# Attention with a separate prologue and a rehearsed order of filler

### Which function is being tuned?

```python
# x: (8, 4096, 1024) f32; 16 heads of 64; feed-forward of 3072 with int weights * 1/127
xn = layernorm(x)
q, k, v = xn @ Wq.T + bq, xn @ Wk.T + bk, xn @ Wv.T + bv        # split into heads
q, k = rope(q), rope(k)
scores = where(causal, q @ k.T / sqrt(64), -inf)
attn = exp(scores - max) / (sum(exp(scores - max)) + 1e-8)
s = (attn @ v) @ Wo.T + bo
h = silu(xn @ wg.T) * (xn @ wu.T)
g = silu(h @ wd.T)
out = x + s * g
```

### What does the change do?

- A prologue computes layer norm, all transposes, and pair 0's query, key and value projections before the first scores. Its products rotate over four pairs of banks (FF, the two score buffers, CC). ScalarE normalizes all tokens and evicts transposes and keys, VectorE evicts queries and values. GpSimd normalizes none.
- The order of blocks is plainly pair by pair. A context is split into pieces of one step; where pieces and filler stand between two scores comes from a rehearsal of the engines' times, in place of fixed slots.
- PR has 10 buffers for 8, the values have 4 slots for 3, the queries 8 for 10. The conversion of the feed-forward weights starts at slot 20, not 150.

```diff
 def context_blocks(it):
-    if it == 0:
-        return [(5, [0, 1, 2])]
-    return ([(5, [0, 1, 2, 3])] + [(i + 3, [i, i + 1]) for i in range(4, 4 * it, 2)]
-            + [(4 * it + 4, [4 * it, 4 * it + 1, 4 * it + 2])])
+    return [[i, i + 1] for i in range(0, 4 * it, 2)] + [[4 * it, 4 * it + 1, 4 * it + 2]]
+VSLOT = (0, 1, 2, 3, 0, 1, 3, 2)
...
-        self.order = group_order(nIT)
+        self.order = [(g, it) for g in range(NG) for it in range(nIT)]
...
+        f = [("T", 0, 0, 0), ("T", 0, 0, 1)]
+        for tt in range(nIT):
+            more = [[("T", 0, tt + 1, half)] if tt + 1 < nIT else [] for half in range(2)]
+            f += more[0] + [("P", 0, tt, 0)] + more[1] + [("V", 0, tt, 0)]
+        self.npre = len(f)
...
+    def _rehearse(self):
+        n = self.n
+        unit, to_act, to_pe, evict_f, evict_c = 216, 290, 120, 2200, 2500
...
+        while s + 1 < n or pi < len(self.pieces):
+            if s + 1 < n:
+                cols = self._columns(s + 1)
+                pe = max(pe, exp_done[s - 1] + to_pe if s >= 1 else 0) + unit * cols / 512
+                begin = max(act, pe + to_act, ended[self.freed[s - 9] - 1] + to_act if s >= 9 else 0)
+                act = begin + (921 if cols == 512 else 510)
+                exp_done[s + 1] = begin + (1024 if cols == 512 else 600)
+            limit = exp_done[s] + to_pe if 0 <= s and s + 2 < n else (1e12 if s >= 0 else 400)
...
+                if late or (c_at is not None and c_at <= pe and s - oldest >= 7):
+                    pick = "c"
+                elif f_at is not None and f_at <= pe and credit >= 1:
+                    pick = "f"
+                elif c_at is not None and c_at <= pe:
+                    pick = "c"
+                elif f_at is not None and f_at <= pe and (credit > -8 or s + 2 >= n):
+                    pick = "f"
...
-        QK = sb("QK", [128, 10 * 512 + 2 * S], BF16)
+        QK = sb("QK", [128, 8 * 512 + 2 * S], BF16)
-        PR = sb("PR", [128, 8 * 1024], BF16)
+        PR = sb("PR", [128, 10 * 1024], BF16)
...
+        Vs = [VT[:, i * nJT * 192:(i + 1) * nJT * 192] for i in range(3)] + [lnx[:, 0:nJT * 192]]
...
+        pre = [FF, SS[:, 0:1024], SS[:, 1024:2048], CC]
...
# gpsimd
-                    if s >= 150 and s % 12 == 0 and converted < NWT:
+                    if s >= 20 and s % 12 == 0 and converted < NWT:
...
# tensor
+                for _ in range(16 * NPRE):
+                    next(filler)
+                for k in range(4):
+                    pe.wait_ge(s_pev[k], 2 * len(range(k, NPRE, 4)))
...
-                    for _ in range(plan.fill_units.get(s, 0)):
-                        next(filler)
-                    for k in plan.half_at.get(s, []):
+                    for item in plan.items.get(s, []):
+                        if item == "f":
+                            next(filler)
+                            continue
...
# scalar
+                for u in range(nIT + 1):
+                    if u < nIT:
+                        scale(4 * u)
+                        norm(4 * u)
+                        norm(4 * u + 1)
+                    if u > 0:
+                        tokens_evict(4 * u - 2)
+                        tokens_evict(4 * u - 1)
+                    if u < nIT:
+                        scale(4 * u + 2)
+                        norm(4 * u + 2)
+                        norm(4 * u + 3)
+                        tokens_evict(4 * u)
+                        tokens_evict(4 * u + 1)
+                    if u > 0:
...
+                        keys_evict(u - 1)
+                for s in range(NSTEP):
...
# vector
+                for u in range(nIT + 2):
+                    if u < nIT:
+                        ln_stats(4 * u)
+                        ln_stats(4 * u + 1)
+                    if u > 1:
...
+                        values_evict(n, pre[n % 4], s_pev[n % 4])
+                    if u < nIT:
+                        ln_shift(4 * u)
+                        ln_stats(4 * u + 2)
+                        ln_stats(4 * u + 3)
+                    if 0 < u <= nIT:
+                        queries_evict(u - 1)
+                    if u < nIT:
+                        ln_shift(4 * u + 2)
+                    if 0 < u <= nIT:
+                        n = plan.at["P", 0, u - 1, 0]
+                        for what in ("Q", "K"):
+                            for _ in rope(what, n):
+                                pass
```

More of the change, by code:

```diff
@@ L89, in __init__ @@
             b = self.first[g, it]
-            for n, (slot, steps) in enumerate(blocks):
+            for n, block in enumerate(blocks):
                 for k in range(2):
-                    self.half_at.setdefault(b + slot + k, []).append(len(self.halves))
-                    self.halves.append(([b + i for i in steps], k ^ (nblock & 1), n == 0 and k == 0,
-                                        n == len(blocks) - 1 and k == 0, k == 0))
-                nblock += 1
[L96 to L101, removed]
+                    for i in block:
+                        self.pieces.append((b + i, k ^ (nblock & 1), halves, n == 0 and k == 0 and i == 0,
+                                            n == len(blocks) - 1, i == block[0], k == 0 and i == block[0]))
+                        self.block_steps.append((b + block[0], b + block[-1]))
+                    self.half_last.add(len(self.pieces) - 1)
+                    halves += 1
+                for i in block:
+                    self.freed[b + i] = halves
+                nblock += 1
+            self.group_end[G] = halves
         self._order(nIT)
-        self._place(nIT)
-        self._vector_jobs(nIT)
+        self._rehearse()
+        self._vector_jobs()
     def last_step(self, g, it):
@@ L109, in _order @@
     def _order(self, nIT):
[L111 to L122, removed]
@@ L123, in _order @@
-        self.fill = f
+        f = [("T", 0, 0, 0), ("T", 0, 0, 1)]
[3 more added lines that the diff above has]
+        self.npre = len(f)
+        f += [("P", 1, tt, 0) for tt in range(nIT)] + [("V", 1, tt, 0) for tt in range(nIT)]
+        for g in range(2, NG):
+            f += [("P", g, tt, 0) for tt in range(nIT)]
+            if g in (3, 5):
+                f += [("V", g // 2 + 1, tt, 0) for tt in range(nIT)]
@@ new lines, in _order @@
+        due, early = {}, {}
+        for kind, g, tt, _ in f[self.npre:]:
+            if kind == "V":
+                used = [g_old for g_old in range(2 * g) for v in (2 * g, 2 * g + 1) if VSLOT[g_old] == VSLOT[v]]
+                early[kind, g, tt, 0] = max([self.last_step(g_old, nIT - 1) + 7 for g_old in used] + [-1])
+                begin, end = max(early[kind, g, tt, 0], self.first[2 * g - 2, 0]), self.first[2 * g, 0] - 8
+                due[kind, g, tt, 0] = begin + (tt + 1) * (end - begin) // nIT - 20
+            else:
+                due[kind, g, tt, 0] = self.first[g, tt] - 40
+                G = self.pos[g, tt]
+                early[kind, g, tt, 0] = max([self.last_step(g - 2, nIT - 1) + 2 if g > 1 else -1]
+                                            + [self.last_step(*self.order[G - 8]) + 2 if G >= 8 else -1])
@@ L124, in _order @@
+        f[self.npre:] = sorted(f[self.npre:], key=lambda a: due[a])
+        self.fill = f
+        self.due, self.early = [due[a] for a in f[self.npre:]], [early[a] for a in f[self.npre:]]
+        run = 1 << 30
+        for k in reversed(range(len(self.due))):
+            run = min(run, self.due[k])
+            self.due[k] = run
         self.at = {k: n for n, k in enumerate(f)}
         self.rope_at = {}
-        for n, (kind, g, tt, _) in enumerate(f):
+        for kind, g, tt, _ in f:
             if kind == "P":
@@ L129, in _order @@
                 self.rope_at["K", g, tt] = len(self.rope_at)
[L131 to L183, removed]
-                    break
[L185 to L194, removed]
@@ L196, in _vector_jobs, with _columns @@
-    def _vector_jobs(self, nIT):
+    def _columns(self, s):
+        return sum(w for _, w, _, _ in key_tiles(self.steps[s][1], self.steps[s][2]))
+    def _rehearse(self):
+        n = self.n
+        unit, to_act, to_pe, evict_f, evict_c = 216, 290, 120, 2200, 2500
+        exp_done, ended, self.items = {}, {}, {}
+        self.fill_done, self.evict_at, self.ends_at = {}, {}, {}
+        pe = act = f_free = c_free = credit = 0.0
+        pi = fi = units = 0
+        left = len(self.due) * 16
+        s = -1
+        while s + 1 < n or pi < len(self.pieces):
[6 more added lines that the diff above has]
+            limit = exp_done[s] + to_pe if 0 <= s and s + 2 < n else (1e12 if s >= 0 else 400)
+            rate = max([((k + 1 - fi) * 16 - units) / max(self.due[k] - s - 2 * (k - fi), 3)
+                        for k in range(fi, len(self.due))] + [0.0])
+            credit = min(credit + rate, 8.0)
+            slot = self.items.setdefault(s, [])
+            while pi < len(self.pieces) or fi < len(self.due):
+                late = f_ok = c_at = None
```

(172 more changed lines are left out.)

206 lines of the change are left out of this document (68 added, 138 removed).

### What does the profiler show before the change?

The page is one execution under the profiler, slowest core; times in us unless marked ns, Lnnn a source line. Parts: engine busy times, 40 slices in busy tenths (PEclk is TensorE's granted clock), DMA queues, the critical chain, the costliest instruction groups (busy, mean ns, idle before and its releaser), DMA issues.

```text
span 2421.1 us, 46300 instructions; the slowest of 8 cores (2413.5 to 2421.1 us)
## 1 busy us (share of the span) xinstructions
PE 2245.1 (93%) x16384; PEld 1110.0 (46%) x16384; DVE 1055.5 (44%) x2116; ACT 1193.4 (49%) x1386; POOL 194.9 (8%) x222
## 2 busy tenths in 40 slices
PE   3578899999899989999998999999999999999998
PEld 2244454554455545555433444444444444444444
DVE  3577654665857467475752222121312212221322
ACT  2146789899898979989895101011111101111110
POOL 1323311000000000000000000000101000000000
PEclk8789999999999999999999999999999999999999
DMA  6122113002130222320026547564655646465553
GB/s 160 51 59 66 39 37 66 20 15 51 30 64 10 34 34 41 58 43 6 12 53 171 163 145 212 152 201 148 210 154 160 199 149 209 148 209 152 170 153 105
DMA packets 117019, 251.63 MB, mean 104 GB/s; under 512 B 14656, under 2 KB 25152, under 8 KB 114496
## 3 DMA queue, kind: packets, MB, share of 16 engines
q1 hardware_dynamic: 101088, 181.03, 25.2%
q0 software_dynamic: 15712, 67.65, 12.4%
HBM read 250.72 MB, written 44.04 MB: 122 GB/s over the span
## 4 chain that ended last, share of the span: by engine, by line
PE 77%; DVE 7%; ACT 6%; issue 5%; DMA 2%; POOL 2%; DVEq 0%; SPq 0%; ACTq 0%; POOLq 0%
PE CC L548 15%; PE SS L677 13%; PE FF L548 11%; PE SS L614 8%; PE SS L691 7%; PE FF L691 7%; PE CC L677 6%; PE FF L677 6%; ACT PR L719 6%; PE SS L704 2%; POOL lnx L421 2%; PE CC L704 2%; DMA lnx<-wsc 2%; DVE nrm L775 1%; DVE lnst L861 1%
## 5 line engine op out<-in xcount | busy, mean ns | idle before, releaser
L719 ACT ACTIVATE PR<-SS 128x1024 bf16<-128x1024 f32 (+1 forms) x1088 | 1026.9, 1005 | 201.7 <-PE SS L614 185.0
L548 PE MATMUL CC<-PR,VT 64*128 64x512 bf16 (+3 forms) x4608 | 628.7, 363 | 37.7 <-DVE nrm L775 31.9
L614 PE MATMUL SS<-QK 64*128 64x512 bf16 (+3 forms) x2304 | 425.4, 363 | 56.4 <-ACT PR L719 30.5
L548 PEld LDWEIGHTS CC<-PR,VT 64*128 64x128 bf16 x4608 | 242.1, 94 | 221.5 <-issue 104.4
L677 PE MATMUL SS<-xnT,lnx 128*128 128x512 bf16 x1536 | 339.7, 379 | 2.5 <-DMA lnx<-wsc 2.5
L548 PE MATMUL FF<-xnT,wqk 64*128 64x512 bf16 x2048 | 313.7, 386 | 19.3 <-DVE xnT L803 16.8
L614 PEld LDWEIGHTS SS<-QK 64*128 64x128 bf16 x2304 | 135.1, 94 | 258.7 <-issue 192.4
L677 PEld LDWEIGHTS SS<-xnT,lnx 128*128 128x128 bf16 x1536 | 150.1, 98 | 184.4 <-issue 3.9
L691 PE MATMUL SS<-lnx,QK 128*128 128x512 bf16 x768 | 228.4, 379 | 0.0
L691 PE MATMUL FF<-lnx,QK 128*128 128x512 bf16 x768 | 228.4, 379 | 0.0
L756 ACT ACTIVATE rsc<-FF 128x512 bf16<-128x512 f32 x32 | 17.4, 596 | 374.1 <-PE FF L691 374.1
(11 more groups left out here) (74 smaller groups left out, 1626.2 us busy)
## 6 DMA issues: line engine op xcount, KB each, us to landing
lnx<-wsc SPq DMA_DIRECT2D x576, 256.0 KB, 2.8
wsc<-wf_l POOLq DMA_DIRECT2D x72, 256.0 KB, 4.4
VT<-x POOLq DMA_DIRECT2D x32, 512.0 KB, 10.3
out<-VT POOLq DMA_DIRECT2D x56, 256.0 KB, 3.6
lnx<-x SPq DMA_DIRECT2D x17, 512.0 KB, 4.5
ctx_d<-cbs SPq DMA_DIRECT2D x64, 128.0 KB, 2.4
VT<-x SPq DMA_DIRECT2D x15, 512.0 KB, 4.5
wqk<-ctx_d POOLq DMA_DIRECT2D x4, 1024.0 KB, 14.8
```

What stands on the lines that cost most here:

```text
L548: return pe.matmul(out, w[r], x[r], start=start, stop=stop, skip_group_check=True, tile_position=(64 * h, 0))
L614: mm = pe.matmul(Sl[(s + 1) % 2][:, h * 512 + off:h * 512 + off + w], Ks[g % 2][64 * h:64 * h + 64, j * 128:(j + 1) * 128], q[64 * h:64 * ...
L719: act.activation(P3[s % 8][:, :, 0:w], Sl3[s % 2][:, :, 0:w], AF.Exp, scale=0.125).then_inc(s_exp, 1)
```

### How fast was the old version?

| what | before |
|---|---|
| time, median of 3 (lowest, highest) | 2421.63 us (2420.83, 2422.38) |
| the profiled execution: its own time | 2422.62 us |
| its span (slowest core) | 2421.1 us |
| TensorE matmul busy | 2245.1 us (93%) |
| ScalarE busy | 1193.4 us (49%) |
| VectorE busy | 1055.5 us (44%) |
| exponentials of 512 columns (L719) | 1088, 1026.9 us busy |
| granted TensorE clock, over the cores | 0.979 to 0.985 |

### What did the forecast say?

The prediction took ScalarE's exponentials to hold late attention, behind a prologue without scores. It summed prologue 150, attention 1,066 and feed-forward 1,118 to 2,334 us, 8 in 10 between 2,290 and 2,395.

### Faster or slower?

About level: a run takes 0.49% more time than it did.

| what | before | after |
|---|---|---|
| time, median of 5 | 2422.38 us | 2433.88 us |
| ratio, 95% interval | | 1.0049 (1.0032 to 1.0067) |
| span of the profiled execution | 2421.1 us | 2430.3 us |
| first scores on TensorE | 43.31 us | 204.09 us |
| first feed-forward product | 1303.65 us | 1313.15 us |

The change makes the kernel slower by 0.5%. The feed-forward part takes as long as before, and attention hands over 9.5 us later. So the whole difference lies in the first 1,310 us.

A forecast was written before the change was run, and what follows sets the result against it.

The forecast's parts named there:

- about 16 us a block: Prologue, per 512 tokens: about 11 us of ScalarE's work plus some 4 to 5 us more of waiting.
- a prologue of 150 us: Start of the kernel, in which no score runs: 15 + 8 * 16 + 7 us.
- The sum of ScalarE's work, 11 us: Prologue, per 512 tokens: four normalizations, four evictions, a key eviction and small steps on ScalarE, about 11 us.
- The slow case that I named: Prologue at 23 us a block, 205 us in all, attention at middle pace: 2,463 us; slower by over 0.2%: 0.09.
- Its other half: Attention keeps the middle pace of 1.05 us, 1,140 us, because TensorE, not the order, limits the steps.
- I take 0.98 us: Attention after the prologue: 0.98 us for each of 1,088 exponentials, 1,066 us, through rehearsed order and ten probability buffers.
- those 31.9 us: Attention: waits behind the context eviction, 31.9 us, most of which rehearsed order and ten probability buffers should take away.
- the 1,118 us of the forecast: Feed-forward part, after attention: left alone by the change, some 1,118 us.

### Why was the prediction wrong?

The forecast was 2,334 us and faster; it came out 2433.88 us and slower by 0.5%.

**The main cause.** The new prologue lasts 204 us, in which no exponential runs, while the old kernel, for all its idle engines, does 59 exponentials by then and 132 by 300 us (the new one 92). The prologue is long because VectorE's fixed order closes a circle through three engines, 24.2 us for each 512 tokens. With nothing but VectorE's order changed, most blocks take 14.5 to 15.9 us, the first exponential starts at 144.4 us for 204.6, and the kernel takes 2376.12 us, 0.9801 (0.9784 to 0.9819) of the kernel before. So the sign of the result hangs on that order.

**The step that failed: "about 16 us a block", and so "a prologue of 150 us".** It measured 24.2 us and 204 us, which is 54 of the missing 100 us. The sum of ScalarE's work, 11 us, was right within 1 us (two pairs of normalizations of 2.37 us, two of evictions of 1.91 us, 0.68 and about 1 us). The waits were wrong. I counted one, the projection and its query eviction between the second and the third normalization, at 4 to 5 us; it measured 6.60 us. Moving the shift of 0.15 us, which makes the normalization's bias, ahead of that eviction alone took a block from 24.2 to 19.4 us and the kernel to 2405.41 us. The second link was missed: the key eviction stands last on ScalarE, the rope (the rotation of queries and keys) waits for it, the next statistics stand behind the rope on VectorE, and the next normalizations behind them, for which ScalarE waited 6.91 us more. Cutting it too took a block to 15.1 us in the mean of five, with TensorE's clock higher in most of them. So 16 us a block was to be had, but not in the order that was forecast. I added up one engine's work and one wait, instead of following the dependence once round until it came back to the same operation a block later.

**The clock in the circle.** The slow case that I named, 23 us a block from a chain of engines with a cold TensorE (its clock at the lower level), had nearly the block's length, 24.2 us, and its prologue of 205 us; I gave that side 9 in 100. Its other half, the old pace for 1,140 us of attention, did not come. And the cold TensorE is the smaller part of the block. With the shift alone moved the clock from 0 to 140 us stayed at 0.83, and a block took 19.4 us. With both links cut a block whose projection still ran at the low level took 15.67 us. With products without use put into TensorE's waits the kernel took 2435.47 us, no better; there the clock was seldom up in the projections, but where it was up, a block was 22.45 us long even so. So the clock is worth 1.8 us a block and the order some 8 to 9 us. With shorter waits the clock came up by itself, from 0.80 to 0.96 between 60 and 100 us.

**"I take 0.98 us" an exponential, 1,066 us of attention.** The stage took 1,109 us, 1.02 us each; this is the other 43 us. The direction was right: after 300 us the pace went from 1.047 to 1.015 us, and waits behind the context eviction fell from 31.9 to 17.9 us. The size was not: from 1.05 to 0.98 us an exponential are 74 us over the stage, and the only waits that were priced for it are those 31.9 us. Of the pace's gain of 32 us about 8 us belong to the longer ring (with 8 buffers the kernel took 2443.7 us); how much the rehearsed order, the plain order of blocks and the removal of layer norm carry of the rest was not separated. ScalarE still waits 97 us for TensorE, 6 us of them just before its first exponential. In the middle of the stage TensorE had been busy for 191 of 200 us before the change, which the forecast took for not fully used. Its amount of work explains little of the waits: with half of the filler's products left out ScalarE still waited 92 us, and the stage shrank by 25 us. One large wait, 8.7 us, was traced to VectorE doing rope and the contexts' normalization ahead of a context eviction, and one of 5.05 us to value weights that are loaded late. Most of the rest are 146 gaps of less than 1 us each, 55 us in all, and their cause stays open.

**What held.** The feed-forward part took 1,117 us for the 1,118 us of the forecast. And a gain in the prologue comes through nearly in full: with VectorE's order changed the first exponential started 60 us earlier, attention took 1,111 us for 1,109, and the kernel took 2376.12 us for 2433.88.

### What carries over to other kernels?

A stage of several engines with fixed orders can be as long as its longest circle of dependences and not as the work of its busiest engine: here 24.2 us a block against 10 us of ScalarE's work. Follow one operation through every queue, with what merely stands ahead of it, until it returns one block later, and put a small operation that others wait for ahead of a large one that it doesn't need. Before a threaded start is replaced by a separate prologue, count how much of the main work the threaded one gets done in the same time: here 59 steps by 204 us, which by estimate only a prologue of under about 195 us repays at the new pace (204 less the 9.5 us of the later hand-over). The prologue with the first exponential at 173.64 us fits this: that kernel took 0.9924 of the time before the change.

### What did the runs show of the hardware that was not expected?

TensorE's granted clock did not stay up when the waits were filled with products. Behind 5.41 us of them without a gap came waits of 1.94, 0.53 and 1.16 us around the transposes, and the next projection's first half still took 3.60 us; in the block before it, with waits of 1.94, 0.53 and 1.21 us, it took 1.90 us. 3.60 us for what takes 1.90 us is the level of 1.2 GHz against that of 2.4 GHz. Over the eight cores 3 of 48 such projections ran wholly at the full clock, and blocks with nearly the same waits came out both ways.
